# Two graph layers: 16 contiguous edge columns a tile instead of 17 by unit, own weights in the same step

**Profiler page.** One profiled execution on the slowest core, in us unless ns is written; L12 is line 12 of the kernel. 1 busy time (PEld: TensorE's weight loads), 2 busy tenths in 40 slices (PEclk: granted clock), 3 DMA queues, 4 the chain that ended last, 5 costly groups with the idle time before them and its releaser, 6 DMA issues. The chain is left out here.

```text
span 2352.2 us, 43432 instructions
## 1 busy us (share of the span) xinstructions
PE 1688.2 (72%) x13383; PEld 970.3 (41%) x13384; DVE 1093.6 (46%) x1947; ACT 760.0 (32%) x2383; POOL 1241.2 (53%) x1297
## 2 busy tenths in 40 slices
PE   6367788787888577877877858882676676667765
PEld 4134444444444334444443434451344444444444
DVE  7423334333334143444443434341666666666667
ACT  6400011100111011111111111121566666666766
POOL 2356566565664455555554545415555555556551
PEclk9968788988888878788878878786777877887878
DMA  7778878777786677777777767637688888888883
GB/s 217 276 258 288 291 259 270 265 268 265 262 270 206 207 255 262 247 261 256 250 259 256 231 231 242 234 105 268 214 267 268 267 272 268 268 265 267 268 267 104
DMA packets 139994, 585.27 MB, mean 249 GB/s; under 512 B 30615, under 2 KB 32751, under 8 KB 139945
## 3 DMA queue, kind: packets, MB, share of 16 engines
q0 software_dynamic: 100272, 497.49, 64.2%
q1 hardware_dynamic: 32563, 67.72, 8.7%
q10 hardware_dynamic: 7110, 19.43, 2.2%
HBM read 534.42 MB, written 50.12 MB: 249 GB/s over the span
## 5 line engine op out<-in xcount | busy, mean ns | idle before, releaser
L708 POOL DMA_INDIRECT ring_c<-table,slot_c x834 | 803.0, 963 | 657.4 <-issue 225.4
L1204 POOL DMA_INDIRECT ring<-table,slot x417 | 412.9, 990 | 296.7 <-issue 101.7
L1455 PE MATMUL ps_acc<-ring,hot_f 128*32 128x195 f32 x3136 | 270.4, 385 | 193.2 <-issue 145.9
L958 DVE TENSOR_TENSOR hots<-iota,units 128x256 f32<-128x256 bf16 x102 | 43.1, 424 | 534.5 <-remote 139.8
L1349 ACT ACTIVATE ring<-ring,weight x1152 | 279.0, 335 | 0.6
L1455 PEld LDWEIGHTS ps_acc<-ring,hot_f 128*32 128x32 f32 x3136 | 142.6, 124 | 317.1 <-issue 232.7
L1621 DVE TENSOR_TENSOR ring<-ring,ps_w 128x3120 f32 x72 | 242.6, 3397 | 15.4 <-issue 10.2
L901 PE MATMUL ps_yb<-weights,sum_tb 128*128 128x512 f32 (+1 forms) x576 | 218.5, 540 | 27.8 <-issue 26.5
L901 PE MATMUL ps_ya<-weights,sum_ta 128*128 128x512 f32 (+1 forms) x576 | 196.0, 497 | 0.0
L906 PE MATMUL ps_sum0a<-ring_c,hots 128*32 128x192 f32 x1600 | 134.1, 360 | 72.7 <-issue 63.0
L906 PE MATMUL ps_sum1a<-ring_c,hots 128*32 128x192 f32 x1536 | 135.1, 363 | 69.0 <-issue 68.8
(11 more groups left out here) (296 smaller groups left out, 2083.7 us busy)
## 6 DMA issues: line engine op xcount, KB each, us to landing
ring_c<-table,slot_c POOLq DMA_INDIRECT x834
table<-weights SPq DMA_DIRECT2D x25, 396.0 KB
table<-nodes SPq DMA_DIRECT2D x25, 384.0 KB
table<-nodes ACTq DMA_DIRECT2D x25, 384.0 KB
turned_table<-weights SPq DMA_DIRECT2D x25, 384.0 KB
nodes<-in_x ACTq DMA_DIRECT2D x24, 384.0 KB
turned_g<-turned_table SPq DMA_DIRECT2D x24, 384.0 KB
out_x<-nodes SPq DMA_DIRECT2D x24, 384.0 KB
```

The lines of the kernel that those rows point to most:

```text
L708: eng.indirect_dma_start(out=ring[:, t * QH + k, :], out_offset=None, in_=table, in_offset=bass.IndirectOffsetOnAxis(ap=slot[t][:, k:k + 1 ...
L958: eng.tensor_tensor(hots[k][:, :, :].rearrange("p (s c) d -> p s c d", c=CPU), iota0[:, :].unsqueeze(1).unsqueeze(2).to_broadcast([P, 2, C ...
L1204: eng.indirect_dma_start(out=ring[:, b * RB + at * FROW:b * RB + (at + 1) * FROW], out_offset=None, in_=table3, in_offset=bass.IndirectOff ...
L1455: last = eng.matmul(acc_of(s, g), hot_f[:, c, s * UD:(s + 1) * UD], ring[:, x0 + g * GW:x0 + (g + 1) * GW], start=False, stop=True, skip_g ...
```

**Timings so far.**

| what | value |
|---|---|
| time, median of 3 | 1830.25 us (1828.44 to 1830.68) |
| span of the profiled execution | 2352.2 us |
| PE / DVE / ACT / POOL busy | 72% / 46% / 32% / 53% |
| granted TensorE clock, first convolution (500 to 700 us) | 0.83 |
| gathers of both convolutions | 834, mean 963 ns |
| indexed gathers of the attention | 417, mean 990 ns |

**Computes.**

```python
def gcn_conv(x, edge_index, W, b, n_nodes):     # 3125 nodes, 50000 edges sorted by dst, plus self loops
    ...
    norm = dinv[src] * dinv[dst]
    h = x @ W.T                                  # 768 x 768
    msg = h[src] * norm[:, None]
    out = jax.ops.segment_sum(msg, dst, num_segments=n_nodes)
    return out + b
...
    h = jnp.maximum(_layernorm(x, axis=-1), 0.0)
    x = x + _L0_gnn_ref(h, edge_index, ...)      # conv, relu, conv
    h = jnp.maximum(_layernorm(x, axis=-1), 0.0)
    x = x + _L1_gnn_ref(h, ...)                  # graph attention, 12 heads of 64
```

**Patch.** The edges of all tiles are laid on a grid of 16 columns for a tile, one after the other, with a lag carried from tile to tile. Unit s of a tile is then multiplied with the 6 or 7 columns that can hold its edges (SPAN), 27 in all, the last two of them being the next tile's first. If the grid does not fit the edges everywhere, all tiles fall back to lists of their own. The 17th column, its product, its addition on VectorE and the clearing of the sums are gone; ScalarE copies the tile's own rows into the sums ahead of the columns, with 16 copies. TensorE multiplies a tile by the weights at the end of its own step, and in the second convolution after the features of two tiles back and the transposition of the last one. VectorE takes the product of the last tile before the one-hot matrices of the present one. The preamble computes, fetches and decodes a second list for the grid; of the old list, still used by the attention, the last two groups are decoded at the start of the first convolution.

```diff
+CS = US * CPU
+CL = 10
+SPAN = [tuple(range(max(4 * s - 1, 0), 4 * s + 6)) for s in range(US)]
+FREED = [(0, 1, 2), (3, 4, 5, 6), (7, 8, 9, 10), (11, 12, 13, 14, 15)]
+LANDS = [(0, 1), (2, 3, 4, 5), (6, 7, 8, 9), (10, 11, 12, 13), (14, 15)]
+NEEDS = [(0, 1), (2,), (3,), (4,)]
...
+        def decode_pair(eng, cols, i):
+            q0 = i * (2 * QB)
+            n0 = i * STAGES + 1
+            quads = [P, 2 * QB, US]
+            eng.wait_ge(u_dec, n0)
+            eng.wait_ge(u_cols, i + 1)
...
+                    eng.sem_inc(k_step, 1)
+                    link(eng.tensor_reduce(tq_c[:, :], over_c[:, :], mybir.AxisListType.X, ALU.add))
+                    link(eng.tensor_scalar(tq_c[:, :], tq_c[:, :], -1.0, 0.0, ALU.add, ALU.max))
...
+                    link(eng.tensor_tensor(miss[:, 1, :], from_e[:, 1:US + 1], high[:, :], ALU.subtract))
+                    link(eng.tensor_tensor(miss[:, 0, :], miss[:, 0, :], n_of, ALU.min))
+                    link(eng.tensor_reduce(missed[:, :], miss[:, :, :].rearrange("p a s -> p (a s)"), mybir.AxisListType.X, ALU.max))
+                    link(eng.tensor_single_scalar(missed[:, :], missed[:, :], 0.0, ALU.is_gt))
+                    eng.sem_inc(k_step, 1)
...
+                    early = eng.value_load(qptr[0:1, NT + 2:NT + 3], min_val=1, max_val=QCAP // (2 * QB) - 2)
+                    some = eng.value_load(cpair[0:1, 0:1], min_val=1, max_val=CN // 2)
+                    eng.sem_inc(k_dec, 1)
+                    with eng.Fori(0, some) as i:
...
+                        eng.tensor_single_scalar(cidx[:, ds(q0, 2 * CB), :], both_c[:, :, :], (1 << SHIFT) - 1, ALU.bitwise_and)
+                        eng.tensor_single_scalar(dst_c[:, :, :], both_c[:, :, :], SHIFT, ALU.arith_shift_right).then_inc(k_dec, 1)
+                        eng.wait_ge(k_dec, i * 4 + 3)
+                        eng.tensor_tensor(near_c[:, :, :], dst_c[:, :, :], tile_c[:, ds(q0, 2 * CB)].unsqueeze(2).to_broadcast([P, 2 * CB, CS]), ALU.subtract).then_inc(k_dec, 1)
+                        eng.wait_ge(k_dec, i * 4 + 4)
+                        eng.scalar_tensor_tensor(out=cdl[:, ds(q0, 2 * CB), :], in0=out_c[:, :, :], scalar=-ALLOF, in1=near_c[:, :, :], op0=ALU.mult, op1=ALU.add).then_inc(k_dec, 1)
...
+                def conv_quads(eng, j, body):
+                    begin = eng.value_load(cptr[0:1, ds(j, 1)], min_val=0, max_val=CMAX - 1)
+                    end = eng.value_load(cptr[0:1, ds(j + 1, 1)], min_val=1, max_val=CMAX)
+                    with eng.Fori(begin, end) as q:
+                        body(q)
...
                         def fetch(q, nu):
-                            def ask(t, k, landed):
-                                eng.indirect_dma_start(out=ring[:, t * QH + k, :], out_offset=None, in_=table,
-                                                       in_offset=bass.IndirectOffsetOnAxis(ap=slot[t][:, k:k + 1], axis=0)).then_inc(landed, 16)
-                            for t in range(2):
-                                eng.wait_ge(slot_ready[t], q + 1)
+                            for s in range(nu):
+                                mine = FREED[s] if nu == US else (FREED[0], tuple(range(FREED[1][0], CL)))[s]
+                                eng.wait_ge(unit_done[s], q + 1)
                                 eng.sem_inc(passed, 1)
-                                for s in range(2 * t, min(2 * t + 2, nu)):
-                                    eng.wait_ge(unit_done[s], q + 1)
-                                    eng.sem_inc(passed, 1)
-                                    for c in range(CPU):
-                                        ask(t, (s - 2 * t) * CPU + c, rows_in[s])
-                            eng.wait_ge(extra_done, q + 1)
-                            eng.sem_inc(passed, 1)
-                            ask(1, QH, extra_in)
-                        last, total = gathered["last"], gathered["total"]
+                                for k in mine:
+                                    if nu < US and k == FREED[2][0]:
+                                        eng.wait_ge(unit_done[2], last + 1)
+                                        eng.sem_inc(passed, 1)
+                                    t, at = k // (CS // 2), k % (CS // 2)
+                                    if at == 0:
+                                        eng.wait_ge(slot_ready[t], q + 1)
+                                        eng.sem_inc(passed, 1)
+                                    eng.indirect_dma_start(out=ring[:, k, :], out_offset=None, in_=table,
+                                                           in_offset=bass.IndirectOffsetOnAxis(ap=slot[t][:, at:at + 1], axis=0)).then_inc(rows_in[land_of(k)], 16)
...
+                        def lay_own(j, par):
+                            if not isinstance(j, int) or j >= 2:
+                                eng.wait_ge(s_tr, j - 1)
+                            for s in range(units_of(j)):
+                                for g in range(US):
+                                    last = eng.activation(block_of(par, s, g), node(j)[s * UD:(s + 1) * UD, g * GB:(g + 1) * GB], ACT.Copy)
+                            last.then_inc(s_own, 1)
...
-                                    for t in range(2):
-                                        for s in range(2 * t, min(2 * t + 2, units_of(j))):
-                                            eng.wait_ge(rows_in[s], q * (16 * CPU) + 16 * CPU)
-                                        if t == 1:
-                                            eng.wait_ge(extra_in, q * 16 + 16)
-                                        next_slot(t, q + 1)
-                                end = quads_of(eng, j, follow)
-                            if not first and has(j, 2):
...
+                                    for g in range(3):
+                                        eng.wait_ge(rows_in[g], q * (16 * len(LANDS[g])) + 16 * len(LANDS[g]))
+                                    next_slot(0, q + 1)
+                                    if not is_last(j):
+                                        for g in (3, 4):
+                                            eng.wait_ge(rows_in[g], q * (16 * len(LANDS[g])) + 16 * len(LANDS[g]))
+                                    next_slot(1, q + 1)
+                                conv_quads(eng, j, follow)
+                                if not isinstance(j, int) or j + 1 < NT:
+                                    lay_own(j + 1, 1 - par)
+                            if not first and has(j, 0) and (not isinstance(j, int) or j + 1 < NT):
...
                         def step(j, par):
                             if has(j, 0):
-                                eng.wait_ge(s_clear, j + 1)
+                                eng.wait_ge(s_own, j + 1)
                                 eng.sem_inc(passed, 1)
 
                                 def visit(q):
                                     for s in range(units_of(j)):
-                                        eng.wait_ge(hot_ready[s // 2], q + 1)
-                                        eng.wait_ge(rows_in[s], q * (16 * CPU) + 16 * CPU)
-                                        for c in range(CPU):
-                                            last = add(par, s, hots[s // 2][:, (s % 2) * CPU + c, :], ring[:, s * CPU + c, :])
+                                        eng.wait_ge(hot_ready[s], q + 1)
+                                        for g in NEEDS[s]:
+                                            eng.wait_ge(rows_in[g], q * (16 * len(LANDS[g])) + 16 * len(LANDS[g]))
+                                        for at, k in enumerate(SPAN[s]):
+                                            if k == CS:
+                                                eng.wait_ge(rows_in[0], q * (16 * len(LANDS[0])) + 32 * len(LANDS[0]))
+                                            for g in range(US):
+                                                last = eng.matmul(block_of(par, s, g), hots[s][:, at, :], ring[:, k % CS, g * GB:(g + 1) * GB], start=False, stop=True, skip_group_check=True)
                                         last.then_inc(unit_done[s], 1)
...
-                                weigh(j - 1)
+                                conv_quads(eng, j, visit)
                             if not first:
-                                if has(j, 3):
-                                    features(j - 3)
                                 if has(j, 2):
-                                    turn(j - 2)
-                            if has(j, 1) and not is_last(j - 1):
-                                weigh(j - 1)
-                        staged(eng, 1 if first else 3, step)
+                                    features(j - 2)
+                                if has(j, 1):
+                                    turn(j - 1)
+                            if has(j, 0):
+                                weigh(j)
+                        staged(eng, 0 if first else 2, step)
 
...
```

(150 more changed lines are left out.)

488 lines of the change are left out of this document (295 added, 193 removed).

**After the run.** The kernel now needs 5.7% more time.

The kernel takes 1934.44 us (1931.0 to 1937.94, 4 runs) for 1829.35 us before (1828.11 to 1830.68, 4 runs): a ratio of 1.0573, 95% interval 1.0558 to 1.0588. It is 105 us slower. The prediction had 1870 us, with a range of 1780 to 1960.

The account below looks back on a forecast made before the run. The prediction took the conv stages as a loop of gathers and TensorE blocks, neither alone the limit. Its sum: 1830 - 20 (first layer) + 48 (second) + 12 (preamble) = 1870 us, range 1780 to 1960.

Parts of the forecast that it names:

- A loss of about 48 us in the second convolution: Second convolution: releases come late behind TensorE's longer block, so the layer loses about 48 us.
- That GpSimd's time beyond its starts was a wait for TensorE's releases: Both convolutions: 17 gathers take 26.6 and 30.9 us, starts 21.3 us; the remainder is GpSimd waiting for TensorE to release columns.
- the tile before was put at 24 us: Second convolution before the change: a tile of the timed run, 522 us shorter than the profile, was estimated at 24 us.
- near 26 us: Second convolution after: weights 9.62 us, about 6 for features, transposition and ScalarE's copies, with the transposition's wait near 26 us a tile.
- part of about 6 us: Second convolution: features, transposition and ScalarE's copies, now preceded by 16 copies of own rows, add about 6 us.
- 27 columns take 10.0 us: TensorE's column products: 0.37 us a column, 10.0 us for 27 against 5.9 for 16, net +1.2 us a tile.
- 20 to 21.5 us a tile: First convolution after: TensorE needs 20.3 us a tile, as much as 16 gathers, so 20 to 21.5 us.
- 20 us won: First convolution: from a tile estimated at 21.5 us before, the layer wins about 20 us.
- forecast +12 us: Preamble: a second chain of small VectorE steps and round trips, less two decoded groups of 5.6 us, about +12 us.
- That a busier TensorE might be granted less clock: TensorE: more busy, it may be granted less than the 0.82 to 0.87 of now; no time given.
- The case named for the other side: Both layers: GpSimd's starts stay the limit, hiding TensorE's extra work; 57 us off against 12, 1785 us; faster had chance 0.35.

**Why the prediction had the side right and the size wrong.**

The forecast was 1870 us, 40 us slower than before; measured were 1934.4 us, 105 us slower. A tile is 128 destinations, and its time is read from the profiles whose span is that of the timed runs. What was said, in order:

- The main cause of the 105 us is ScalarE's order in the second convolution. The change put the normalization of the last tile, which waits for that tile's product with the weights, ahead of the present tile's slot copies (the indices of the next gathers); before, it stood behind them. The gathers of the next tile therefore wait for weights, variance and normalization. Between 700 and 1180 us ScalarE waited 215.4 us for the variance (0.2 us before the change), and GpSimd 134.0 us for slot copies (2.7 us before). With the normalization moved behind the slot copies and nothing else changed, the kernel took 1853.9 us for 1934.4. The Trainium skill, "PSUM — Partial Sum Buffer", section "Engine vs sequencer instructions", says that ScalarE's queue is strictly first in, first out; the trace agrees, as the two slot copies of 0.2 us each came right behind a normalization that had waited 11.93 us.
- A loss of about 48 us in the second convolution was forecast, a tile of 26 us for 24, since columns would be released late behind TensorE's longer block. This is the step that failed. The second convolution lost 128.3 us, and in the kernel after GpSimd hardly waits for released columns there at all, 3.9 us between 700 and 1180 us. The prediction had counted engines' work and never followed what ScalarE waits for at the head of its step, though the order of the calls was in the diff. The mechanism it named shows only once the first wait is gone: with the normalization late GpSimd waits 93 us for columns in the same stretch.
- That GpSimd's time beyond its starts was a wait for TensorE's releases was read from the profile of 2352.2 us. There it waited 98.5 us for TensorE's sums of the second convolution between 950 and 1350 us. In a second profile of the same kernel, with a span of 1831.2 us, such waits came to 4.8 us between 700 and 1180 us: a tile took 21.9 us, and 17 starts of 1.25 us are 21.3. What stretched the first profile stays open.
- So the tile before was put at 24 us for 21.9, which alone hid 48 us of the loss. That the tile after, "near 26 us" for 27.4, came close was luck: its terms were TensorE's work, which the runs do not bear out as the limit. With both of ScalarE's waits removed, the same TensorE work fits in a tile of 21.3 us: the second convolution took 498.0 us there, 23 tile steps and a last product of 8 us.
- That ScalarE's 16 copies of own rows, ahead of the features' copies, would lengthen TensorE's block was foreseen, as part of about 6 us. In the kernel after it does not show: TensorE waited 1.6 us to transpose between 700 and 1180 us. With the normalization late it waited 50.8 us there, and with those copies (and the loading of the next tile's input rows) moved behind as well, the kernel took 1793.7 us. The two places on ScalarE together are worth 141 us, more than the whole loss.
- "27 columns take 10.0 us", 0.37 each: 200 records, 25 columns, took 8.33 us, 0.33 each. The Trainium skill, "TensorEngine Tiling (Array Packing)", section "Key Properties", says that different tiles of the array can run products in parallel; the trace agrees, as the 200 records over a quarter of the array, 192 features each, took 0.22 ns a feature, and the 24 records of the weights over the whole array, half of them 512 and half 256 wide, took 7.91 us, 0.86 ns. Leaving out 9 of the 27 columns, products that the result needs, was worth only 9.6 us, so this term was hardly on the path.
- The first convolution: forecast 20 to 21.5 us a tile and 20 us won, measured 20.6 for 21.1 and 11.1 won. Between 300 and 500 us 160 gathers started with either kernel, one each 1.25 us, which makes 20.0 us for 16 and 21.3 for 17; over the whole convolution only 0.5 us a tile was won, and what held back the rest was not followed.
- The preamble: forecast +12 us. The first gather starts at 106.3 us for 97.2, +9.1. Not forecast were 16.4 us less between the convolutions and 8.2 us more behind them, which are in part the weights' new place by one tile step; the trace was not followed further there.
- That a busier TensorE might be granted less clock went the other way, as the last section shows.
- The case named for the other side, 57 us of gathers off against 12, 1785 us, is near what the change reaches (1793.7 us) once ScalarE's two places are mended.

**What to carry to other kernels.**

When work moves from one step of a software pipeline to another, write down for each engine what the first instruction of its step waits for, and whether something cheap that another engine needs stands behind it; here two copies of 0.2 us behind a normalization cost 80 us. A queue of small index copies that feeds the gathers belongs ahead of everything that waits for a result. An operand that is taken from the next tile joins two steps: here it turned a late start into a wait of TensorE in the same step, and leaving out its products, which the result needs, was worth 59 us. And where a profile is much longer than the timed runs, profile again before reading waits from it: here that profile named a wait that the kernel hardly has at its usual speed.

**What the runs showed of the hardware.**

In these traces the granted clock fell behind a stand of TensorE and was higher where TensorE was busier. In the kernel after, TensorE ran 8.4 us at 1.00 (2.4 GHz), stood for 5.5 us, and had 0.55 in the next 5.5 us, close to the lower level of 1.2 GHz (columns: start and end, length, busy time of PE, PEld, DVE, ACT and POOL with counts, granted clock, DMA share, GB/s):

```profile
1031.30:1039.70 8.40, 8.35 (x201) 6.43 (x200) 4.64 (x11) 2.69 (x8) 0.83 (x2) 1.00 0.44 176
1039.70:1045.20 5.50, 0.00 (x0) 0.00 (x0) 0.00 (x0) 4.42 (x14) 4.28 (x5) 0.83 0.66 199
1045.20:1050.70 5.50, 5.38 (x34) 4.17 (x35) 1.46 (x4) 1.56 (x7) 3.98 (x6) 0.55 0.96 325
1050.70:1058.60 7.90, 7.90 (x27) 4.46 (x25) 0.00 (x0) 0.67 (x2) 6.07 (x7) 1.00 1.00 386
```

There the 16 records of two columns took 1.51 us and the features 3.01 us; in a tile with the normalization late they took 0.86 and 1.62 us, less by the factor of 1.8 that lies between 1.00 and 0.55. So in this tile the wait of 5.5 us cost about 2 us more than it lasted. From 750 to 1150 us TensorE was busy 319 us at 0.88 after the change, 350 at 0.93 with the normalization late, and 368 at 1.00 with the copies of own rows late, too.
